# Copying the queue pads inside memory, and three changes of order in a decoder layer with routed experts

**Trace summary.** How to read it: one execution, slowest core, us unless ns; L and a number is a source line. 1 busy time by engine, 2 the same in 40 slices (tenths; PEclk the granted TensorE clock), 3 DMA queues, 4 the chain that set the end, 5 groups by cost and what they waited for, 6 DMA issues and landing times.

```text
span 638.4 us, 18350 instructions
## 1 busy us (share of the span) xinstructions
PE 517.3 (81%) x5098; PEld 400.9 (63%) x5099; DVE 363.0 (57%) x1527; ACT 336.5 (53%) x1203; POOL 387.9 (61%) x595
## 2 busy tenths in 40 slices
PE   2888888888988888885029999999999999994994
PEld 1555555555555555542018888888888888883883
DVE  1468778777777778764204455455545555552553
ACT  2266666666666666563005666666666666660112
POOL 6453666666666666556604677767777767773441
PEclk9599999999999999996558999999999999997998
DMA  9999999722211212222774555556655655657993
GB/s 204 282 271 344 356 338 339 244 82 82 82 72 72 82 72 73 80 77 104 267 259 135 178 174 180 181 162 188 180 178 174 183 167 177 186 170 274 422 418 91
DMA packets 83454, 121.31 MB, mean 190 GB/s; under 512 B 13779, under 2 KB 73181, under 8 KB 81376
## 3 DMA queue, kind: packets, MB, share of 16 engines
q1 hardware_dynamic: 64416, 78.79, 40.8%
q0 software_dynamic: 13824, 37.78, 16.5%
q10 hardware_dynamic: 5184, 4.36, 2.1%
HBM read 56.07 MB, written 69.01 MB: 196 GB/s over the span
## 4 chain that ended last, share of the span: by engine, by line
PE 44%; POOL 13%; issue 13%; DVE 10%; ACT 7%; DMA 7%; ACTq 4%; POOLq 0%; SPq 0%; DVEq 0%
PE bank L777 16%; PE bank L794 10%; POOL queues L519 10%; PE bank L767 7%; DMA out<-fin 3%; DVE kP L1030 3%; PE bank L585 3%; PE bank L787 3%; ACT pr L854 2%; DMA wall<-results 2%; ACT qS L903 2%; ACTq L293 2%; POOL rz L485 1%; POOL rz L479 1%; ACTq L299 1%
## 5 line engine op out<-in xcount | busy, mean ns | idle before, releaser
L541 POOL DMA_INDIRECT results<-ys,wcol x152 | 149.8, 986 | 26.0 <-POOL pscrap L530 23.9
L519 POOL DMA_INDIRECT queues<-x,xidx x128 | 128.7, 1005 | 36.7 <-issue 36.1
L777 PE MATMUL bank<-wall,xtT 128*128 x616 | 129.3, 334 | 0.1
L854 ACT ACTIVATE pr<-bank,nmax 128x128 f32<-128x128 f32 x256 | 90.7, 370 | 21.1 <-DVE nmax L1007 21.1
L777 PEld LDWEIGHTS bank<-wall,xtT 128*128 128x128 f32 x616 | 99.3, 195 | 0.7 <-issue 0.5
L946 ACT ACTIVATE ys<-bank,wcol 128x256 f32<-128x256 f32 x152 | 72.0, 474 | 43.9 <-PE bank L794 43.3
L1204 DVE SCALAR_TENSOR_TENSOR tg<-th,bank 128x96 f32<-128x96 f32 x154 | 39.1, 254 | 98.4 <-ACT th L939 98.4
L767 PE MATMUL bank<-ident,xt 128*128 128x128 f32 x310 | 63.8, 288 | 37.7 <-DMA xt<-queues 23.4
L767 PEld LDWEIGHTS bank<-ident,xt 128*128 128x128 f32 x310 | 59.3, 198 | 52.3 <-DMA xt<-queues 24.7
L794 PE MATMUL bank<-wall,hT 96*128 x304 | 91.4, 382 | 0.0
L931 ACT COPY xtT<-bank 128x256 f32<-128x256 f32 x155 | 56.6, 365 | 24.6 <-PE bank L767 22.0
(11 more groups left out here) (176 smaller groups left out, 872.0 us busy)
## 6 DMA issues: line engine op xcount, KB each, us to landing
xt<-queues SPq DMA_DIRECT2D x162, 160.0 KB, 2.2
results<-zeros SPq DMA_DIRECT2D x16, 1024.0 KB
wall<-results SPq DMA_DIRECT2D x16, 1024.0 KB, 13.7
queues<-zeros SPq DMA_DIRECT2D x34, 160.0 KB, 4.5
wall<-in_L_ffn_w_gate SPq DMA_DIRECT2D x4, 768.0 KB, 11.5
wall<-in_L_ffn_w_up SPq DMA_DIRECT2D x4, 768.0 KB, 13.2
wall<-in_L_ffn_w_down SPq DMA_DIRECT2D x4, 768.0 KB, 13.1
queues<-zeros ACTq DMA_DIRECT2D x16, 160.0 KB, 3.8
```

The source lines that it names most:

```text
L519: pool.indirect_dma_start(xg, bass.IndirectOffsetOnAxis(ap=xidx[:, par, k:k + 1], axis=0), x2[:, par, :], None, bounds_check=last_row, oob ...
L541: pool.indirect_dma_start(yr, bass.IndirectOffsetOnAxis(ap=wcol[:, u, 1:2], axis=0), ys[:, u, :], None, bounds_check=last_y, oob_is_err=Fa ...
L777: ins = pe.matmul(bank[2 + u % 2][:, 0:2 * INTER].rearrange("p (g i) -> p g i", g=2), xtT[:, u % 2, kk, :], wall[:, bass.ds(e, GU)].rearrange(
L854: ins = act.activation(pr[:, g % 2, q, :], pS[g % 2][:, q * P:(q + 1) * P], ACT.Exp, bias=nmax[:, 4 * g + q:4 * g + q + 1], accum_out=den[ ...
```

**Starting point.**

| what | us |
|---|---|
| median of three runs | 637.79 |
| the profiled execution | 640.41 (its span 638.4) |
| PE busy in the span | 517.3 (81%) |
| POOL busy | 387.9 (61%) |
| DVE busy | 363.0 (57%) |
| ACT busy | 336.5 (53%) |
| start of the first scores of the dilated attention | 12.75 |
| pads issued from, to | 308.0, 325.0 |
| first block of the second half starts to load | 328.8 |

**Computes.**

```python
x = _layernorm(x + _L0_attn_ref(x), axis=-1)                  # dilated attention, segments of 64, every 2nd token
x = _layernorm(x + _L0_xattn_ref(x, ctx_512, Wq, Wkv_expand, Wout), axis=-1)   # 16 heads, causal, latent of 64
x = _layernorm(x + _L0_ffn_ref(x, gate_w, w_gate, w_up, w_down), axis=-1)      # 32 experts, top 8
# inside _L0_ffn_ref, T = 2048 tokens, K = 8, E = 32, C = 2 * (T*K // E) = 1024
probs = softmax(x @ gate_w);  w, sel = top_k(probs, K);  w = w / sum(w)
slot = where(pos < C, se * C + pos, E * C)        # a queue of at most C rows for each expert
xg = x_pad[t_slot].reshape(E, C, H)
y = einsum("eci,eih->ech", silu(xg @ w_gate) * (xg @ w_up), w_down)
out = zeros((T + 1, H)).at[t_slot].add(w_slot[:, None] * y)
```

**Change tried.** Four parts. The pads are no longer written from the zeros in SBUF: each is copied from the first idle block of the queues in device memory, which holds zeros, with source and destination seen as 16 pieces of 8 rows (10,240 B) instead of 128 rows. The first scores are put ahead of the turning of the small weights, on TensorE and on ScalarE, with a small copy on ScalarE before them. In each step the scaling of the query comes before the router's exponential and the values. In the last step, the copy of the routed activations that is kept in SBUF comes after the eight scatters instead of before them.

```diff
@@
         def pad_queues(eng, engine, first, last):
+            idle = NE * STRIDE
+            eng.wait_ge(idle_zero, 16 * IDLE)
             for e0 in range(first, last, 8):
                 rows = neighbours(engine, tab_p[0:1, e0:e0 + 8], NE * STRIDE - P)
                 for r in rows:
-                    eng.dma_start(xg[bass.ds(r, P), :], zeros[:, :]).then_inc(pad_zero, 16)
+                    eng.dma_start(xg[bass.ds(r, P), :].rearrange("(a b) w -> a (b w)", a=16),
+                                  xg[idle:idle + P, :].rearrange("(a b) w -> a (b w)", a=16)).then_inc(pad_zero, 16)
@@ GpSimd, in step
+                    last = isinstance(r, int) and r == NB - 1
                     pool.wait_ge(dveR.sem, dveR.at(r, "idx"))
-                    pool.tensor_copy(xs[:, bass.ds(r, 1), :].rearrange("p r d -> p (r d)"), x2[:, par, 0:D]
-                                     ).then_inc(kept, 1)
+                    if not last:
+                        keep(r, par)
                     for k in range(TOPK):
...
+                    if last:
+                        keep(r, par)
@@ TensorE: the wait for the small weights, their twelve transposes and the wait for their copies
-            pe.wait_ge(consts, FIRST_CONST)
-            pe.wait_ge(small_loaded, 16 * 4)
...
+            def small_weights():
+
+                pe.wait_ge(small_loaded, 16 * 4)
...
+                ins.then_inc(wt_ps, 1)
+                pe.wait_ge(wt_sb, 3)
@@
+            pe.wait_ge(consts, FIRST_CONST)
             front(0, 0)
+            small_weights()
             pe.wait_ge(consts, B_CONST)
@@ ScalarE, in step
                 if b is not None:
                     exps(b, 3)
-                if r is not None:
-                    act.wait_ge(dveR.sem, dveR.at(r, "clamp"))
-                    act.activation(er[:, :], lc[:, :], ACT.Exp).then_inc(actR.sem, 1)
-                if a is not None:
-                    act.wait_ge(dveK, a + 1)
-                    act.copy(vX[:, par, :, 0:4:3, :],
-                             pC[:, D:2 * D].rearrange("p (j s c) -> p j s c", s=2, c=HD)).then_inc(actA.sem, 1)
+                if a is not None:
                     act.wait_ge(peA.sem, peA.at(a, "q"))
                     for s in range(2):
                         ins = act.activation(flat2(qS[:, s, :, :]), pX[:, 0:D], ACT.Copy, scale=qmask[:, s:s + 1])
                     ins.then_inc(actA.sem, 1)
+                if r is not None:
+                    act.wait_ge(dveR.sem, dveR.at(r, "clamp"))
+                    act.activation(er[:, :], lc[:, :], ACT.Exp).then_inc(actR.sem, 1)
+                if a is not None:
+                    act.wait_ge(dveK, a + 1)
+                    act.copy(vX[:, par, :, 0:4:3, :],
+                             pC[:, D:2 * D].rearrange("p (j s c) -> p j s c", s=2, c=HD)).then_inc(actA.sem, 1)
@@ ScalarE, at the start (the copies of the small weights are now in small_weights, the 64 rows of wkvT first)
+            act.wait_ge(consts, FIRST_CONST)
+            act.copy(early[:, :], ident[0:1, 0:1])
             turned_context(0)
             exps_A(0)
+            small_weights()
             three_stages(act, step, lambda: None)
```

More of the change, by code:

```diff
@@ L174, in build @@
         pscrap = sb("pscrap", [1, 1])
+        early = sb("early", [1, 1])
         nb = sb("nb", [P, 2, 4])
@@ L214, in build @@
         peA = Steps(sem("peA"), "cT s o kv x1T q")
-        actA = Steps(sem("actA"), "cT e v q")
+        actA = Steps(sem("actA"), "cT e q v")
         actX = Steps(sem("actX"), "r a")
@@ L474, in late_constants, with keep @@
                 assert n == N_CONST, n
+            def keep(r, par):
+                pool.tensor_copy(xs[:, bass.ds(r, 1), :].rearrange("p r d -> p (r d)"), x2[:, par, 0:D]
+                                 ).then_inc(kept, 1)
             def root_r(k):
@@ L561, in _ @@
         def _(pe):
-            pe.wait_ge(consts, FIRST_CONST)
-            pe.wait_ge(small_loaded, 16 * 4)
[L564 to L577, removed]
+            def small_weights():
+                pe.wait_ge(small_loaded, 16 * 4)
+                for m in range(2):
+                    for kk in range(2):
+                        pe.transpose(bank[4][:, (kk * 2 + m) * P:(kk * 2 + m + 1) * P],
+                                     pr[:, 0, :, :].rearrange("p a b -> p (a b)")[:, m * D + kk * P:m * D + kk * P + P],
+                                     ident[:, :])
+                        ins = pe.transpose(bank[5][:, (kk * 2 + m) * P:(kk * 2 + m + 1) * P],
+                                     pr[:, 1, :, :].rearrange("p a b -> p (a b)")[:, m * D + kk * P:m * D + kk * P + P],
+                                     ident[:, :])
+                for m in range(4):
+                    ins = pe.transpose(bank[6][0:LAT, m * P:(m + 1) * P],
+                                       prT[:, 0, :, :].rearrange("p a b -> p (a b)")[:, m * LAT:(m + 1) * LAT],
+                                       ident[:, :])
+                ins.then_inc(wt_ps, 1)
+                pe.wait_ge(wt_sb, 3)
             def scores(b, g, par):
@@ L841, in _, with small_weights @@
             act.dma_start(gw[:, :, :], gate_w.rearrange("(k p) e -> p k e", p=P)).then_inc(small_loaded, 16)
[L842 to L846, removed]
+            def small_weights():
+                act.wait_ge(wt_ps, 1)
+                act.copy(wkvT[0:LAT, :], bank[6][0:LAT, :]).then_inc(wt_sb, 1)
+                act.copy(wqT[:, :, :].rearrange("p a b -> p (a b)"), bank[4][:, :]).then_inc(wt_sb, 1)
+                act.copy(woT[:, :, :].rearrange("p a b -> p (a b)"), bank[5][:, :]).then_inc(wt_sb, 1)
             def exps(b, g):
@@ L893, in step @@
                     exps(b, 3)
+                if a is not None:
+                    act.wait_ge(peA.sem, peA.at(a, "q"))
+                    for s in range(2):
+                        ins = act.activation(flat2(qS[:, s, :, :]), pX[:, 0:D], ACT.Copy, scale=qmask[:, s:s + 1])
+                    ins.then_inc(actA.sem, 1)
                 if r is not None:
@@ L900, in step @@
                              pC[:, D:2 * D].rearrange("p (j s c) -> p j s c", s=2, c=HD)).then_inc(actA.sem, 1)
[L901 to L904, removed]
                 if b is not None:
```

**Effect.** New time over old: 0.9902, so faster.

The changed kernel takes 632.51 us (median of ten runs, 631.95 to 634.75), beside 639.33 us for the kernel before (ten runs, 637.58 to 640.54): a ratio of 0.9902, 95% interval 0.9885 to 0.9918, or 6.3 us less. The profiled execution took 633.54 us, its span 631.5 us, where the span before was 638.4.

The account below looks back on a forecast made before the run. The prediction took the pads' stretch as bound by the DMA engines, the start by GpSimd's constants and the steps by VectorE's short wait for scores: 637.8 - 2.5 - 0.8 - 1.7 = 632.8 us, range 629.5 to 638.5 us.

Parts of the forecast that it names:

- The term of the steps: Each step with a router: query scaled about 0.9 us earlier, gaining 0.2 us at most in 14 steps; 1.7 us counted.
- the charge for the router's exponential: In each step: the router's exponential would reach the product that uses it on VectorE about 0.25 us later.
- The term of the pads: Pads before the second half: 10,240 B pieces at 422 GB/s take 12.4 us, 3.5 us less at best; 2.5 us counted.
- The way to the other side: Pads: copies inside memory run at half rate, 25 to 32 us, total about 645 us; slower by over 0.3%: 0.16.
- The term of the start: Kernel start: scores some 4 us earlier, but the first product waits for GpSimd's constants, ending at 15.40 us; gain 0.8 us.

**Why the prediction was right in its total and wrong in its terms.**

The forecast was 632.8 us, and 632.5 us was measured, 0.9902 of the time before. That the total came out so close is luck: the gain in the steps was, by the trace, over three times its forecast, the pads cost time where they were to save it, and these two errors cancelled.

**The main cause is that the query is scaled before the values.** In each step ScalarE used to copy the values first, and these wait until VectorE has copied the keys (0.60 us of idle time in the step read); only then came the query, on which the first scores, their maxima and, on VectorE behind the maxima, the scatter indices hang. GpSimd's scatters start from the indices, and the root that it computes behind them lets VectorE normalise the next rows, so each step's interval contains this path. With only ScalarE's order changed the 13 intervals between scatter indices fell from 220.3 to 214.2 us, 0.48 us each, and the kernel took 0.9932 of the time before; with everything else changed and that order put back they took 220.4 us, and the kernel was at 0.998 of the time before instead of 0.990. With the query ahead of the values but behind the exponential they took 213.3 us, and the kernel 0.9895 of the time before: the values and their wait for the keys were the cost, not the 0.25 us of the exponential.

**The term of the steps, forecast at 1.7 us, measured about 6.1 us in the trace.** Timed, the order on ScalarE alone gave 4.3 us (2.8 to 5.9), and putting it back in the changed kernel took away 5.0 us, by the two ratios. The forecast was 0.2 us in each step: the 0.45 us that VectorE waited for the scores, less 0.25 us for an exponential that comes later. The path was named rightly, and so was its bound: VectorE waited 0.45 us for the scores before it took their maxima, and no more than this wait can be gained while VectorE's own work stays. The step that failed was the charge for the router's exponential. It was said to reach the product that uses it 0.25 us late. In the changed kernel it does come 0.7 us later in the step, at 237.03 us, and is done at 237.29; but the product stands on VectorE behind the four copies of the keys and the scan that starts at 237.18, and starts at 237.38 us, 0.20 us after the scan's start, as it did before (243.47 after 243.27). The exponential had 0.8 us of slack, which its own end, 242.67 us, beside the start of the product at 243.47 would have shown; the 0.84 us of the query put ahead of it use that up and little more. The forecast had also put the query only 0.9 us earlier, where it took the exponential's own place, 1.1 us earlier. So the whole wait was won, 0.47 us in every interval but the last two, which have no new sequence to prepare and stayed at 25.1 us together.

**The term of the pads, forecast as a gain of 2.5 us, measured as a loss of 0.8 to 1.7 us.** With the zeros written from SBUF again in the changed kernel, the stretch from the last indices to the first block load went back from 25.07 to 23.40 us. That the stretch is bound by the DMA engines was read rightly. What failed was the rate: 422 GB/s, taken from loads into SBUF in pieces of 8 KB, was given to the whole of the copies, so that the pads would take 12.4 us of the engines instead of 16. By their packets in the trace, the pads took the time of all 16 engines for 15.0 us as 1,280 B rows from SBUF (58.6 ns for a packet on average) and for 14.8 us as 10,240 B packets inside memory (462 ns): 0.2 us less. In two more kernels with the same copy it was 14.6 and 14.5 us. And two things that the forecast left out cost more than that. The first packet of the pads started 1.80 us after the first issue, where it had been 0.86 us, and the two more kernels with the copy had 1.79 and 1.76 us. At the end the engines did not finish together: from 320 us on their share was 0.10 and then 0.03, while the last packet ended at 321.66 us; in the kernel before the share was 0.98 in the last full microsecond before 327, and the last packet ended at 327.60 us. These are the windows of the changed kernel from the first pad's issue to the last one's landing:

```profile
core 0: us, PE busy (x) PEld busy (x) DVE busy (x) ACT busy (x) POOL busy (x), PEclk, DMA share, GB/s
300.60:303.00 2.40, 0.00 (x0) 0.00 (x0) 0.98 (x5) 0.00 (x0) 1.79 (x3) 0.50 0.71 241
303.00:306.00 3.00, 0.00 (x0) 0.00 (x0) 0.00 (x0) 0.00 (x0) 2.39 (x3) 0.50 0.92 273
306.00:309.00 3.00, 0.00 (x0) 0.00 (x0) 0.00 (x0) 0.00 (x0) 2.39 (x4) 0.50 0.99 375
309.00:312.00 3.00, 0.00 (x0) 0.00 (x0) 0.00 (x0) 0.00 (x0) 0.40 (x2) 0.50 1.04 405
312.00:315.00 3.00, 0.00 (x0) 0.00 (x0) 0.00 (x0) 0.28 (x2) 0.00 (x0) 0.50 1.02 344
315.00:318.00 3.00, 0.00 (x0) 0.00 (x0) 0.00 (x0) 0.00 (x0) 0.00 (x0) 0.50 1.01 326
318.00:322.00 4.00, 0.00 (x0) 0.00 (x0) 0.00 (x0) 0.00 (x0) 0.00 (x0) 0.50 0.49 190
```

and these of the kernel before:

```profile
308.00:311.00 3.00, 0.00 (x0) 0.00 (x0) 1.00 (x5) 0.00 (x0) 2.39 (x3) 0.50 0.86 299
311.00:314.00 3.00, 0.00 (x0) 0.00 (x0) 0.00 (x0) 0.00 (x0) 2.39 (x3) 0.50 1.02 343
...
320.00:324.00 4.00, 0.00 (x0) 0.00 (x0) 0.00 (x0) 0.00 (x0) 0.00 (x0) 0.50 1.01 355
324.00:328.00 4.00, 0.00 (x0) 0.00 (x0) 0.00 (x0) 0.28 (x2) 0.00 (x0) 0.50 0.80 287
```

In the middle, from 306 to 318 us, the changed kernel moves 362 GB/s on average (the mean of its four windows), a little more than the 343 to 355 of before and far from 422. It loses at both ends: 241 and 273 GB/s in the first 5.4 us, where the kernel before moved 299 and 343, and 190 GB/s at a DMA share of 0.49 in the last 4 us, where that had 287 at 0.80. Whether this is due to the source lying in memory, to the same 160 KB being read 32 times, or to the larger packets was not told apart: no kernel here copied inside memory in other packets than these. The same copy also varied by itself: the stretch took 25.07 us in the changed kernel, 24.15 and 24.23 us in two others, and 23.4 us in all five with zeros from SBUF.

The Trainium skill, Perfetto Trace Analysis, section DMA Optimizations, says that transfers under 2 KB carry a large overhead each and that gathering them into 4 or 8 KB can raise the throughput a lot. These traces show no such gain, only 1 to 3% less engine time for the pads and a loss over the whole stretch, but size and source changed together here, so they don't test the size alone. The Trainium skill, DMA: Bandwidth & Descriptors, section Latency and other measured facts, gives 214 GB/s per direction as the full rate of copies of 16 KiB rows between tensors in memory; here the profile counted 353 GB/s from 317 to 319 us, when no scatter of GpSimd was under way. The way to the other side that the prediction named, copies at half the rate and a time of about 645 us, did not come.

**The term of the start, forecast at 0.8 us, measured 2.2 us with an interval of 1.2 to 3.1 us** (only the start changed: 0.9966 of the time before). That GpSimd's constants would be the new bound was right: the first product came at 15.87 us in the changed kernel, 0.39 us after the start of the last constant at 15.48, and at 16.29 us before. One pair of traces is little to go by: the product came at 15.54 to 15.87 us in five kernels with the new start and at 16.29 to 16.86 us in three with the old one, 0.9 us earlier on average, close to the forecast. The first scatter indices came at 57.5 to 59.1 us in the five and at 59.8 to 60.0 us in the three, 1.6 us earlier on average. So some 0.65 us is won behind the first product, which the forecast left out; the traces show no single wait that makes it, and it was not followed further.

The copy of the kept activations behind the last scatters was not run alone. The trace gives it nothing to win: GpSimd's scatters were over at 308.87 us, and the pads landed at 322.13 us.

**What to carry to other kernels.**

On an engine that works in order, ask of each operation not only how long it is but what it waits for: an operation of 0.4 us that waits for another engine holds back everything behind it, and to let the operation on the loop's path pass it was worth 0.47 us in each step. When an operation is moved back, compare the end of its result with the start of its consumer before charging the delay; here the slack was 0.8 us. And a DMA rate taken from one full stretch of loads into SBUF did not hold for copies inside memory, nor for the start and the end of a burst; over a burst of 5 MB the ends decided here. Before a kernel is used as a test of the size of pieces, count its packets in the trace: here another way of writing the copy left them as they were.

**What the runs showed of the hardware.**

A copy inside memory written as 128 rows of 1,280 B, which lie behind one another on both sides, was moved in the same 10,240 B packets as one written as 16 pieces; from SBUF the 128 rows of a pad went as 128 packets of 1,280 B. On average a packet of 10,240 B took 455 to 462 ns and one of 1,280 B 58 to 59 ns.

The issue of one pad on the queues of SyncE and ScalarE mostly took 0.52 to 0.55 us for a copy inside memory, and up to 0.75 us; the first four on each queue took 0.33 to 0.40 us with rows from SBUF, and later ones up to 1.22 us. The last issue of a copy began at 312.93 us, 9.2 us before the last pad landed; in the kernel before only 3.6 us lay between. So faster issuing did not bring the landing forward, which agrees with the DMA engines as the bound.
